# Two graph layers on one core: gathered tiles keyed by seven receivers instead of eight, and 84 sender chunks instead of 89

## The chip, the cores and the metric

The kernel runs on one core of a Trainium2 chip. The metric is the device time of one execution in microseconds. Five engines matter: PE (TensorE), DVE (VectorE), ACT (ScalarE), POOL (GpSimd, which here issues the gathers) and SP (SyncE, which issues the plain transfers).

## The reference, cut to what matters

There are 6250 nodes with 64 features, and 200,000 edges, sorted by receiver. Each edge has a sender `src`, a receiver `dst`, and a relation: one of 16 in layer 0, one of 32 in layer 1. In both layers the features are normalised and passed through a ReLU, each edge's sender row is multiplied by its relation's 64x64 matrix, and the products are summed at the receiver.

```
h = relu(layernorm(x));  x = x + segment_sum(h[src] @ weight[type16], dst)
h = relu(layernorm(x))
agg[v, r] = sum of h[src] over edges with dst v and type32 r
x = x + (sum over r of agg[v, r] @ (coeff @ basis)[r]) / max(in_degree, 1) + h @ self_weight + bias
```

The kernel uses the second form in both layers: first it sums the sender rows by (receiver, relation), then it multiplies by the relation's matrix.

## The kernel before, in words

The edges are cut into 56 blocks of 3584. Two thirds of a block, two groups of ten tiles of 128 edges, are **gathered**; the last 1024 edges, eight tiles, are **sorted** by sender. One round of the main loop, here called a turn, handles one block; the loops are written per engine, with registers that say which block is next and how often a block must be repeated. A block is repeated when its receivers or senders do not fit the windows below.

**Gathered groups.** POOL issues one indirect DMA per tile (line 566, `gather_group`), which fetches 128 rows of the table (three bf16 parts of each feature row) into `gath`. It issues ten for group 0 and ten for group 1 in each turn, each group after PE has finished the tiles that used the same buffer (`gather_again`, waits on `s_tiles` and `s_idx`). DVE compares each edge's key, its receiver counted from the tile's first receiver times the number of relations plus the relation, with a row of all keys, and so builds a one-hot matrix (`build_hots`, line 1237, two per group). The row has `NW` receivers times the relations: KEYS = 128 columns in layer 0 and 256 in layer 1. PE multiplies (`tiles`, line 872): `gath` is stationary, the one-hot matrix moves, COLS = 128 columns at a time, three parts, in layer 1 two halves side by side in the array. ACT copies the sums to `agg` (line 722). PE then runs `relations` (line 884), 16 fp32 products whose stationary operand is `agg` with 10 tiles x NW = 80 columns. DVE copies the result `y` (line 1312), PE spreads its 80 rows over 128 receivers with `slothot` (`slots`, line 894), and DVE adds that to `accT` (line 1325).

**Sorted tiles.** Because the 1024 edges are sorted by sender modulo 50, each of the eight tiles needs only a chunk of the table's 50 columns, listed in `CHUNKS`: together 89. An edge outside its tile's chunk would be taken in another turn. DVE builds a one-hot matrix per tile and column (`send`, line 1266, two instructions per tile), PE picks the rows out of `h3` in SBUF (`pick`, line 904, one matmul per column of the chunk, 192 columns moving), ACT copies them (line 732), and PE scatters them by key (`scatter`, line 920; in layer 0 also line 925), with keys from DVE (lines 1277 and 1279). At the end of the block there are relation products in `block_relations` (line 934), and DVE adds them (`add_block`, line 1343).

**Order.** PE's order in a turn: tiles of group 0, picks 0 and 1, relations of group 0, scatter 0, pick 2, slots of group 0, then scatter and pick in turns up to scatter 7, tiles of group 1, relations of group 1 between the halves of the block's relations, slots of group 1. DVE has its own order, written out in the loop's body, from `next_send(3)` to `add_block`; the next turn's register work (`Turn.look`, line 375) comes behind it.

Before the loop there is a setup, in which DVE finds how many windows of NW receivers a tile needs (line 1084) and sorts each block's last 1024 edges.

Of the kernel before, what the change touches and what calls it, by code (L numbers as in the profile page):

```python
# [5 lines left out]
def two_layer_gnn_kernel(nc, x, src, dst, type16, type32, weight0, basis, coeff, self_weight, bias, out):  # L6


    f32, i32, bf16, i16 = mybir.dt.float32, mybir.dt.int32, mybir.dt.bfloat16, mybir.dt.int16
    ALU, ACT, AX = mybir.AluOpType, mybir.ActivationFunctionType, mybir.AxisListType  # L10

    N, D = x.shape
# [3 lines left out]
    P = 128  # L16
# [9 lines left out]
    G = 2 * B  # L26
    GT = 10
    GE = GT * P
    ST = 8
    SE = ST * P  # L30
    assert 2 * GE + SE == BLK
    LASTS = E - (B - 1) * BLK - 2 * GE
    assert 0 < LASTS <= SE and B <= 64
    NW = 8
    GN = GT * NW
    KEYS = [NW * R[l] for l in range(2)]
    COLS = 128
    HALVES = [KEYS[l] // COLS for l in range(2)]
    RC = COLS // NW
    M = [D1, D]  # L40
# [16 lines left out]
    assert SB == [1, 2]  # L57
    PASS = SN * R[1]
    DEEP = 3
    CHUNKS = [(0, 9), (4, 15), (10, 22), (16, 28), (22, 34), (28, 40), (34, 46), (41, 50)]  # L60
    MAXC = max(c1 - c0 for c0, c1 in CHUNKS)
    HOME = 41
    assert all(CHUNKS[(t * HOME) >> 8][0] <= t < CHUNKS[(t * HOME) >> 8][1] for t in range(TT))
    MAXS = ST * ((N - 1) // SN + 1)
    SBITS = 11
    MAXP = max(MAXS, (N - 1) // NW + 1)
    assert MAXP < 1 << SBITS
    SR = 64
    SP2 = SR + B
    SPADS = 8 if LASTS < SE else 3  # L70
    SPAN = P
    MAXW = (N - 1) // NW + 1
    MAXV = (N - 1) // SPAN + 1
    VBITS = MAXV.bit_length()
    ROW = 224
    DP = D + 2
    NO_EDGE = -1000000
# [9 lines left out]
    with ctx:  # L87
        def sb(name, shape, dt=f32):
            return ctx.enter_context(nc.sbuf_tensor(name, shape, dt))
# [4 lines left out]
        def sems(name):  # L94
# [18 lines left out]
        gath = sb("gath", [P, 2, GT, ROW], bf16)  # L113
        idx = sb("idx", [P, 2, GT], i32)
        onehot = sb("onehot", [P, 2, GE])
        agg = sb("agg", [P, RC, GT, NW])
        iotaK = [sb(f"iotaK{l}", [P, HALVES[l], RC, NW], bf16) for l in range(2)]
        keyw = sb("keyw", [P, 2, GT, 8], bf16)
        iotaS = sb("iotaS", [P, SPAN])
# [16 lines left out]
        gi = sb("gi", [P, 2], i32)  # L136
        gj = sb("gj", [P, 2], i32)
        lane = sb("lane", [P, 1], i32)
        lane8i = sb("lane8i", [P, 1], i32)
        lane8 = sb("lane8", [P, 1])  # L140
# [35 lines left out]
        WA, WB, WS, WT, TOTAL = 0, 1, 2, 4, 6  # L176
        SBASE, SPASS = range(2)
        CODE, NODE = 3, 0
        agg_i = agg[:, :, :, :].rearrange("p r c n -> p (r c n)")[:, 0:SE].bitcast(i32)

        flat = swork[:, :, :].rearrange("p a e -> p (a e)")
        srcB = flat[:, 0:SE]
# [7 lines left out]
        assert at + SE // 2 <= 5 * SE  # L190


        nat = [onehot[0:G, 0, :], agg[0:G, :, :, :].rearrange("p r c n -> p (r c n)"), onehot[0:G, 1, :],
               natx[0:G, :]]
        nat_i = [t.bitcast(i32) for t in nat]
        SRC, DST, T16, T32 = range(4)
# [393 lines left out]
        def _(act):  # L590
# [54 lines left out]
            for l in range(2):  # L645
# [71 lines left out]
                def take_tiles(q, b):  # L717
                    for u, (c0, c1) in enumerate(UNIT):
                        if u == 0:
# [3 lines left out]
                                             .rearrange("p r c n -> p c r n"),  # L723
                                             ps[0:MP[l], BANKS[u], 0:(c1 - c0) * COLS]
                                             .rearrange("p (c r n) -> p c r n", c=c1 - c0, r=RC),
# [30 lines left out]
        def _(pe):  # L756
# [85 lines left out]
            for l in range(2):  # L842
# [17 lines left out]
                def tiles(q, b):  # L860
                    for c in range(GT):
# [8 lines left out]
                        for part in range(3):  # L870
                            for half in range(HALVES[l]):
                                last = nc.tensor.matmul(ps[half * D:half * D + M[l], BANKS[u], i * COLS:(i + 1) * COLS],  # L872
                                                        gath[:, b, c, part * DP:part * DP + M[l]],
# [96 lines left out]
        def _(dve):  # L970
# [90 lines left out]
            setup = Chain(dve, s_setup)  # L1061
# [8 lines left out]
            def keys(l, a):  # L1070
# [9 lines left out]
            setup.step(nc.vector.tensor_reduce(out=gi[0:G, 0:1], in_=tmax[0:G, :], axis=AX.X, op=ALU.max))  # L1080
            setup.step(nc.vector.tensor_tensor(gi[0:G, 1:2], gm[0:G, GMAX:GMAX + 1], gm[0:G, GMIN:GMIN + 1],
                                               ALU.subtract))
            for j, n in enumerate((NW, SPAN)):
                setup.step(nc.vector.tensor_scalar(gj[0:G, j:j + 1], gi[0:G, j:j + 1], n.bit_length() - 1, None,
                                                   ALU.arith_shift_right))
            nc.vector.tensor_scalar(gm[0:G, GW:GV + 1], gj[0:G, :], 1.0, None, ALU.add).then_inc(s_gm, 1)
            keys(1, T32)

            dve.wait_ge(s_lane, 1)
            setup.step(nc.vector.tensor_scalar(lane8i[:, :], lane[:, :], NW - 1, None, ALU.bitwise_and))  # L1090
            setup.step(nc.vector.tensor_copy(lane8[:, :], lane8i[:, :]))
            dve.wait_ge(s_tminps, 1)
            nc.vector.tensor_copy(tminT[:, 0:G], ps_rel).then_inc(s_tminT, 1)
            dve.wait_ge(s_rowps, 1)
# [368 lines left out]
```

## Time and profile before

| | us |
|---|---|
| median of 3 runs | 3209.22 (3206.52 to 3215.46) |
| the profiled execution, its own time | 3207.13 |
| its span, first to last instruction | 3205.4 |
| busy: PE, PE weight loads, DVE, POOL, ACT | 2898.1, 2474.4, 2090.1, 2339.0, 871.3 |
| granted TensorE clock, mean | 0.960 |

Busy time leaves out register, branch, semaphore and DMA-issuing instructions. A group's row gives its count, busy time, the mean length of one, then the idle time of its engine right before its instructions and what ended it; "issue" means that the engine waited for nothing that the profile shows. Lengths of matmuls overlap, so their mean is longer than their spacing. The setup takes the first 165 us or so, layer 0 runs to about 1620 us, and layer 1's loop from about 1680 us to the end.

### The profile page before, as it was taken

The numbers are of one execution on the slowest core, as the hardware profiler recorded it, in microseconds if no ns is written. First come the engines' busy times: TensorE is split into PE (matmuls) and PEld (weight loads), VectorE is DVE, ScalarE is ACT, GpSimd is POOL, SyncE is SP. The second block draws the span as 40 slices with busy tenths as digits, with TensorE's granted clock in tenths as the row PEclk, the third lists the DMA queues.
The fourth block names the chain that finished last, engine by engine and source line by source line (L and its number), as shares of the span: only waits on it lengthen the run. The fifth ranks groups of instructions, "written<-read, shape, count | busy, mean of one in ns | idle before, by whom it ended". The sixth has DMA issues, their size and how long they took to land.

```text
span 3205.4 us, 112008 instructions
## 1 busy us (share of the span) xinstructions
PE 2898.1 (90%) x39355; PEld 2474.4 (77%) x39356; DVE 2090.1 (65%) x5790; ACT 871.3 (27%) x2138; POOL 2339.0 (73%) x2300
## 2 busy tenths in 40 slices
PE   3099999999999999999959999999999999999998
PEld 3087777777888777778758888888888888888887
DVE  8866656666666666666676666666666666666666
ACT  2022222222222222222222222222222222222222
POOL 5077777777777777777747777777777777777774
PEclk9999989999999999999969999999999999999999
DMA  4022222222222222222212222222222222222222
GB/s 124 13 62 58 58 58 58 58 59 59 63 60 58 58 58 59 58 58 59 58 59 58 57 57 58 57 57 57 57 58 57 58 57 57 55 54 56 57 57 58
DMA packets 94254, 187.17 MB, mean 58 GB/s; under 512 B 40720, under 2 KB 40726, under 8 KB 94080
## 3 DMA queue, kind: packets, MB, share of 16 engines
q0 software_dynamic: 71680, 113.68, 17.6%
q1 hardware_dynamic: 22555, 73.25, 6.9%
q8 instruction: 10, 0.16, 0.0%
q14 instruction: 9, 0.07, 0.0%
HBM read 179.65 MB, written 7.13 MB: 58 GB/s over the span
## 4 chain that ended last, share of the span: by engine, by line
PE 66%; DVE 9%; issue 9%; DVEq 7%; POOL 5%; DMA 3%; ACT 1%; SPq 0%; POOLq 0%; ACTq 0%
PE ps L904 23%; PE ps L920 17%; PE ps L884 10%; PE ps L872 9%; POOL gath L566 5%; PE ps L934 4%; DVEq L375 3%; DMA gath<-table,idx 2%; DVE swork L1266 2%; PE ps L894 2%; PE ps L925 1%; DVE swork L1130 1%; DVE swork L1131 1%; DVEq L357 1%; DVEq L1336 1%
## 5 line engine op out<-in xcount | busy, mean ns | idle before, releaser
L566 POOL DMA_INDIRECT gath<-table,idx x2240 | 2305.6, 1029 | 814.9 <-issue 657.7
L1266 DVE TENSOR_TENSOR swork<-swork,iotaT 128x768 bf16<-128x768 bf16 (+2 forms) x1804 | 852.7, 522 | 429.3 <-PE ps L904 233.3
L904 PE MATMUL ps<-h,swork 128*128 128x192 bf16 x9968 | 993.9, 250 | 1.1 <-DVE swork L1266 1.1
L904 PEld LDWEIGHTS ps<-h,swork 128*128 128x128 bf16 x9968 | 816.1, 99 | 95.3 <-issue 75.8
L920 PE MATMUL ps<-skeyhot,swork 128*64 128x288 bf16 x8064 | 655.4, 291 | 12.1 <-issue 11.8
L732 ACT ACTIVATE swork<-ps 128x192 bf16<-128x192 f32 x896 | 296.0, 330 | 1345.2 <-PE ps L904 1336.8
L884 PE MATMUL ps<-W,agg 65*80 65x65 f32 (+1 forms) x7168 | 562.5, 237 | 4.0
L872 PE MATMUL ps<-onehot,gath 128*64 128x128 bf16 (+1 forms) x10080 | 475.9, 229 | 97.0 <-DMA gath<-table,idx 59.3
L884 PEld LDWEIGHTS ps<-W,agg 65*80 65x80 f32 (+1 forms) x7168 | 534.9, 153 | 19.9 <-issue 10.1
L872 PEld LDWEIGHTS ps<-onehot,gath 128*64 128x64 bf16 (+1 forms) x10080 | 437.3, 117 | 134.9 <-issue 111.5
L722 ACT ACTIVATE agg<-ps 128x384 f32<-128x384 f32 (+3 forms) x672 | 334.4, 524 | 686.2 <-PE ps L872 456.4
L920 PEld LDWEIGHTS ps<-skeyhot,swork 128*64 128x64 bf16 x8064 | 389.2, 109 | 151.6 <-issue 121.5
L1279 DVE TENSOR_SCALAR skeyhot<-siotaK,skeys 128x576 bf16<-128x576 int16 (+1 forms) x902 | 414.6, 464 | 134.4 <-PE ps L920 132.5
L1237 DVE TENSOR_TENSOR onehot<-iotaK,keyw 128x640 bf16<-128x640 bf16 (+1 forms) x456 | 289.0, 655 | 29.3
L1325 DVE TENSOR_TENSOR accT<-accT,ps 65x128 f32 (+1 forms) x224 | 63.2, 282 | 231.8 <-PE ps L894 231.8
L934 PE MATMUL ps<-swork,W 128*64 128x36 f32 x2688 | 198.3, 228 | 0.0
L934 PEld LDWEIGHTS ps<-swork,W 128*64 128x64 f32 x2688 | 175.4, 139 | 12.6
L1277 DVE TENSOR_SCALAR nhot<-siotaN,snodes 128x36 bf16<-128x36 int16 x451 | 122.9, 272 | 84.7 <-PE ps L925 84.1
L894 PE MATMUL ps<-slothot,y 80*65 80x128 f32 (+1 forms) x448 | 95.7, 296 | 46.8 <-DVE y L1312 46.8
L710 ACT ACTIVATE swork<-swork,first 128x1024 bf16<-128x1024 int32 x114 | 130.5, 1144 | 13.2 <-DMA swork<-sorted_src 13.1
L925 PEld LDWEIGHTS ps<-nhot,ones 128*1 128x1 bf16 x448 | 35.4, 79 | 101.2 <-issue 101.2
L750 ACT ACTIVATE swork<-ps 128x288 f32<-128x288 f32 x168 | 62.9, 409 | 119.2 <-PE ps L920 70.9
(178 smaller groups left out, 901.9 us busy)
## 6 DMA issues: line engine op xcount, KB each, us to landing
swork<-sorted_src SPq DMA_DIRECT2D x114, 512.0 KB
gath<-table,idx POOLq DMA_INDIRECT x2240, 2.5
table<-h SPq DMA_DIRECT2D x10, 495.0 KB, 4.0
out_x<-h SPq DMA_DIRECT2D x5, 280.0 KB
xs<-in_x SPq DMA_DIRECT2D x1, 960.0 KB
onehot<-in_src SPq DMA_DIRECT2D x2, 275.0 KB
agg<-in_dst SPq DMA_DIRECT2D x2, 275.0 KB
onehot<-in_edge_type SPq DMA_DIRECT2D x2, 275.0 KB
```

Of the source, the lines that this page charges most:

```text
L566: nc.gpsimd.indirect_dma_start(out=gath[:, b, c, 0:3 * DP], out_offset=None, in_=table[l], in_offset=bass.IndirectOffsetOnAxis(ap=idx[:, b ...
L722: nc.scalar.activation(agg[0:MP[l], :, c0:c1, :] .rearrange("p r c n -> p c r n"), ps[0:MP[l], BANKS[u], 0:(c1 - c0) * COLS] .rearrange("p ...
L732: nc.scalar.activation(picked[:, j % 2, :], ps_pick[j % 2], ACT.Copy).then_inc(s_picked[l], 1)
L872: last = nc.tensor.matmul(ps[half * D:half * D + M[l], BANKS[u], i * COLS:(i + 1) * COLS], gath[:, b, c, part * DP:part * DP + M[l]], hot_ ...
L884: last = nc.tensor.matmul(ps_y[l], agg[0:MP[l], r, :, :].rearrange("i c n -> i (c n)"), W[l][:, r, :], start=(r == 0), stop=(r == RC - 1))
L894: nc.tensor.matmul(ps_acc[l], y[:, 0:M[l]], slothot[:, :], start=True, stop=True)\
L904: last = nc.tensor.matmul(ps_pick[j % 2], sends[:, j % DEEP, t - c0, :], h3[:, t, :, 0:D], start=(t == c0), stop=(t == c1 - 1))
L920: last = nc.tensor.matmul(ps_S[k][half * D:(half + 1) * D, :], picked[:, j % 2, part * D:(part + 1) * D], skeyhot[:, j % DEEP, at:at + SCOLS],
L934: last = nc.tensor.matmul(ps_so, W2[l][:, r, :], aggS[:, r * SN:(r + 1) * SN], start=(r == 0), stop=(r == HR[l] - 1))
L1237: nc.vector.tensor_tensor(hot_v[l][b][:, cs, :].rearrange("p c (k e) -> p c k e", e=8), iotaK[l][:, :, :, :].rearrange("p h r n -> p (h r n)")
L1266: piece = nc.vector.tensor_tensor(sends[:, j % DEEP, t0 - c0:t1 - c0, :].rearrange("p t (k e) -> p t k e", e=8), offset[:, j * P:(j + 1) * ...
L1279: nc.vector.tensor_scalar(skeyhot[:, j % DEEP, 0:SKEYS[l]], siotaK[l][:, :, :].rearrange("p r n -> p (r n)"), skeys[:, j:j + 1], None, ALU ...
```

## The change

`NW` becomes 7. The keys of a gathered tile shrink to 112 and 224 columns, COLS to 112 (16 x NW, so that there are still 16 relation products per group), the stationary operand of these products to 70 columns, and `slot`, `slothot` and `y` to 70 rows. Division by eight, a shift or a mask, becomes a multiplication and a shift. Five chunks lose one column each (tiles 0, 2, 5, 6 and 7). The limits `MAXP` and `MAXW` follow. `agg` becomes a view of a buffer that keeps its size, as the setup uses it too.

```diff
-    NW = 8
+    NW = 7
     GN = GT * NW
     KEYS = [NW * R[l] for l in range(2)]
-    COLS = 128
+    COLS = 16 * NW
...
-    CHUNKS = [(0, 9), (4, 15), (10, 22), (16, 28), (22, 34), (28, 40), (34, 46), (41, 50)]
+    CHUNKS = [(0, 8), (4, 15), (10, 21), (16, 28), (22, 34), (29, 40), (35, 46), (42, 50)]
...
-    MAXP = max(MAXS, (N - 1) // NW + 1)
+    MAXP = max(MAXS, (N - 1) // NW + 2)
...
-    MAXW = (N - 1) // NW + 1
...
+    SEVENTH, SEVENTH_BITS = 2341, 14
+    assert all(n * SEVENTH >> SEVENTH_BITS >= n // NW for n in range(N)) and N * SEVENTH < 1 << 24
+    MAXW = ((N - 1) * SEVENTH >> SEVENTH_BITS) + 1
+    assert all(n * 37 >> 8 == n // NW for n in range(GN))
...
-        agg = sb("agg", [P, RC, GT, NW])
+        aggs = sb("aggs", [P, GE])
+        agg = aggs[:, 0:RC * GN].rearrange("p (r c n) -> p r c n", r=RC, n=NW)
...
-            for j, n in enumerate((NW, SPAN)):
-                setup.step(nc.vector.tensor_scalar(gj[0:G, j:j + 1], gi[0:G, j:j + 1], n.bit_length() - 1, None,
+            setup.step(nc.vector.tensor_scalar(gi[0:G, 0:1], gi[0:G, 0:1], SEVENTH, None, ALU.mult))
+            for j, bits in enumerate((SEVENTH_BITS, SPAN.bit_length() - 1)):
+                setup.step(nc.vector.tensor_scalar(gj[0:G, j:j + 1], gi[0:G, j:j + 1], bits, None,
                                                    ALU.arith_shift_right))
...
-            setup.step(nc.vector.tensor_scalar(lane8i[:, :], lane[:, :], NW - 1, None, ALU.bitwise_and))
-            setup.step(nc.vector.tensor_copy(lane8[:, :], lane8i[:, :]))
+            setup.step(nc.vector.tensor_scalar(lane8i[:, :], lane[:, :], 37, None, ALU.mult))
+            setup.step(nc.vector.tensor_scalar(lane8i[:, :], lane8i[:, :], 8, None, ALU.arith_shift_right))
+            setup.step(nc.vector.scalar_tensor_tensor(lane8[:, :], lane8i[:, :], float(-NW), lane[:, :],
+                                                      ALU.mult, ALU.add))
```

## Rows read from the trace of the kernel before

**Rows 1.** the page's part 1: busy time, share, instructions.

```profile
PE 2898.1 (90%) x39355; PEld 2474.4 (77%) x39356; DVE 2090.1 (65%) x5790; ACT 871.3 (27%) x2138; POOL 2339.0 (73%) x2300
```

**Rows 2.** groups by form, layer 0, 400 to 1400 us, columns as part 5.

```profile
L566 POOL DMA_INDIRECT gath<-table,idx x764 | 767.5, 1005 | 233.6 <-issue 225.8 <-PE ps L872 5.8 <-ACT idx L654 2.0
...
L1266 DVE TENSOR_TENSOR swork<-swork,iotaT 128x768 bf16<-128x768 bf16 x422 | 215.5, 553 | 143.7 <-PE ps L904 134.1 <-issue 9.5
...
L1279 DVE TENSOR_SCALAR skeyhot<-siotaK,skeys 128x576 bf16<-128x576 int16 x308 | 119.9, 389 | 0.0
...
L1237 DVE TENSOR_TENSOR onehot<-iotaK,keyw 128x640 bf16<-128x640 bf16 x153 | 71.9, 490 | 9.9
L1266 DVE TENSOR_TENSOR swork<-swork,iotaT 128x640 bf16<-128x640 bf16 x115 | 55.9, 486 | 3.7
...
L1266 DVE TENSOR_TENSOR swork<-swork,iotaT 128x512 bf16<-128x512 bf16 x77 | 32.1, 416 | 0.0
```

**Rows 3.** groups by form, layer 1, 2000 to 3000 us.

```profile
L566 POOL DMA_INDIRECT gath<-table,idx x740 | 775.2, 1048 | 225.5 <-issue 215.2 <-PE ps L872 10.4
...
L884 PEld LDWEIGHTS ps<-W,agg 128*80 128x80 f32 x2368 | 175.2, 152 | 4.5
L1279 DVE TENSOR_SCALAR skeyhot<-siotaK,skeys 128x1152 bf16<-128x1152 int16 x296 | 155.5, 535 | 88.7 <-PE ps L920 87.4
...
L1237 DVE TENSOR_TENSOR onehot<-iotaK,keyw 128x1280 bf16<-128x1280 bf16 x148 | 118.5, 821 | 9.7
...
L934 PEld LDWEIGHTS ps<-swork,W 128*64 128x64 f32 x1174 | 74.2, 138 | 2.5
```

**Rows 4.** waits, of 250 to 1590 us, then 1720 to 3090 us.

```profile
PE ps L872 <- DMA gath<-table,idx: 42.9, 32, 2.7
...
PE ps L894 <- DVE y L1312: 39.5, 50, 0.8
```

**Rows 5.** the chain in layer 0: start us, us, what.

```profile
1017.80 2.49 DMA gath<-table,idx
```

**Rows 6.** the chain in layer 1.

```profile
2016.78 1.11 PE ps L904 x12
...
2018.75 0.86 PE ps L904 x9
...
2048.23 1.68 PE ps L872 x60
...
2050.81 2.44 PE ps L884 x32
...
2054.30 0.26 PE ps L894 x2
...
2063.41 0.43 PE ps L894 x2
```

**Rows 7.** POOL by turns: stretch, us, busy (gathers), clock, DMA share, GB/s.

```profile
928.23:953.69 25.46, 19.36 (x20) 0.93 0.26 60
...
1031.70:1059.69 27.99, 21.89 (x20) 1.00 0.23 55
...
1085.16:1111.02 25.86, 19.76 (x20) 0.87 0.26 60
...
2310.78:2337.85 27.07, 20.98 (x20) 1.00 0.23 57
...
2391.94:2418.95 27.01, 20.92 (x20) 1.00 0.25 57
```

**Rows 8.** timeline, layer 1: start us, us, engine, line, count, idle before.

```profile
2213.44 1.56 DVE L1237 TENSOR_TENSOR onehot<-iotaK,keyw 128x1280 bf16<-128x1280 bf16 x2
2213.59 1.49 POOL L566 DMA_INDIRECT gath<-table,idx  x1 [0.30 <-issue]
...
2216.63 0.94 POOL L566 DMA_INDIRECT gath<-table,idx  x1 [0.30 <-issue]
```

**Rows 9.** line 1084: duration ns min/median/max, first and last start us.

```profile
L1084 DVE TENSOR_SCALAR gj<-gi x2: 154/154/154, 43.6 to 43.7; 112x1 int32<-112x1 int32 x2
```

More of the change, by code:

```diff
@@ L178, in two_layer_gnn_kernel @@
         CODE, NODE = 3, 0
-        agg_i = agg[:, :, :, :].rearrange("p r c n -> p (r c n)")[:, 0:SE].bitcast(i32)
+        agg_i = aggs[:, 0:SE].bitcast(i32)
         flat = swork[:, :, :].rearrange("p a e -> p (a e)")
@@ L190, in two_layer_gnn_kernel @@
         assert at + SE // 2 <= 5 * SE
-        nat = [onehot[0:G, 0, :], agg[0:G, :, :, :].rearrange("p r c n -> p (r c n)"), onehot[0:G, 1, :],
+        nat = [onehot[0:G, 0, :], aggs[0:G, :], onehot[0:G, 1, :],
                natx[0:G, :]]
```

## The prediction

> **What bounds the kernel now.** I read the page first, then the by-form table of groups and the table of waits of each layer, then the gathers turn by turn, and at last the chain and the timeline of single turns.
>
> The page invites a wrong reading: PE is busy 90% of the span and POOL 73% [rows 1], so everything taken from PE would seem to come off the time. The by-form table of layer 0 says otherwise. In its 1000 us there are 764 gathers with 767.5 us of busy time and 233.6 us of idle time before them [rows 2]. Together that is the whole stretch: POOL issues gathers without a break, each 1.005 us long after a gap of 0.306 us. The 73% is only this gap not being counted. Twenty gathers make a turn, so POOL needs 20 x 1.311 = 26.2 us for one, and POOL itself hardly ever waits. It is PE that waits: 42.9 us in 32 waits for gathered rows [rows 4], and the chain of a layer 0 turn passes through the gather and 2.49 us of DMA before PE may go on [rows 5]. Layer 0 runs at POOL's pace.
>
> In layer 1 there are 740 gathers in 1000 us, 775.2 + 225.5 us [rows 3]: again no break, 27.05 us a turn. But here PE never waits for a gather, and the chain runs through PE and then DVE: picks, the second group's tiles, its relations, the slot product, and from there 9 us of DVE work and DVE's register arithmetic until PE's next slot product [rows 6]. So in layer 1 both run at the same pace, within 0.06 us in each of four turns [rows 7]. Two engines with separate work do not agree so well by chance. What couples them is in the timeline: a gather takes 0.94 us when it is left alone, but 1.49 us when a VectorE TENSOR_TENSOR is running as it starts [rows 8]. That DVE group began at 2213.44, holds two operations of 0.82 us, and the first ended 0.67 us after the gather's start; the gather was 0.55 us longer. A gather that starts under such a DVE operation thus ends later by what is left of it, less 0.12 us. A blocked gather is set to DVE's time again, and DVE follows PE; so POOL can be held to PE's turn while both look busy.
>
> **POOL's price of a turn.** Unstretched it is 20 x (0.94 + 0.306) = 24.9 us. The stretch is 20 x (1.005 - 0.94) = 1.30 us in layer 0 and 20 x (1.048 - 0.94) = 2.16 us in layer 1. If gathers started at random times, a DVE operation of length d, counted once a turn T, would add 20 x (d - 0.12)^2 / 2 / T. A turn has 16 pieces of L1266 (11 of 768, 3 of 640, 2 of 512 elements), 4 of L1237 and 8 of L1279. With the means of layer 0 [rows 2] the squares sum to 1.320 + 0.274 + 0.290 = 1.884, so 1.44 us for T = 26.2, where 1.30 is measured (0.90 of it). With those of layer 1 [rows 3] for L1237 and L1279, 1.320 + 0.983 + 0.689 = 2.992 gives 2.21 us, where 2.16 is measured (0.98). The formula holds well enough to price a shorter DVE operation.
>
> The Trainium skill, "SBUF — State Buffer", section "Who interferes with whom", says that tensor_tensor with both inputs in SBUF contends with a GpSimd instruction's reads, but infers that it leaves descriptor generation alone. By the second half a gather would never be stretched by L1266 or L1237; the 1.49 us row [rows 8] differs, and the trace decides. By that half the floor would be 24.9 us; this is rival B.
>
> **The change part by part.**
> First, what must not change: the number of turns. I counted on the arrays that the reference draws: of the 1120 gathered tiles none spans more than seven receivers (one spans seven), and no edge of a sorted tile lies outside its chunks, old or new. Both versions therefore run 56 turns a layer.
>
> Tiles (L872): same count, 112 instead of 128 moving columns. The price per column: a pick of 12 chunks takes 1.11 us on the chain and one of 9 takes 0.86 [rows 6], 0.083 us for 192 columns, 0.434 ns each. Sixty matmuls in 30 pairs by 128 x 0.434 ns are 1.67 us, and the row shows 1.68 [rows 6], so columns set it: 0.21 us less per group. From the other side 0, if the weight loads beneath (64 columns, untouched) are as long. I take 0.21.
> The skill, "TensorE: Matmul & The Clock Gate", section "LDWEIGHTS (loading the stationary operand)", gives columns / 1.2 ns for a load. An estimate by that page is 53 ns for 64 columns, so the pair could shrink from 56 to 53 ns only, 0.07 us per group. No row here separates the two.
>
> Relations (L884): the stationary operand has 70 columns instead of 80. Weight loads of 80 columns take 152 ns and of 64 columns 138 ns [rows 3], 0.9 ns a column; busy time per load, 74 against 63 ns, says 0.7. Loads fill this group, so 10 columns by about 0.75 ns by 32 is 0.24 us per group, at least 0, at most 0.28.
> Picks (L904): 5 of 89 matmuls go, 5 x 0.083 = 0.42 us per turn; 3 of them lie in the picks of tiles 5 to 7, which are on layer 1's chain, 2 in picks 0 and 2.
> ACT's evictions shrink by an eighth; they were never the last to be waited for on layer 1's chain, worth nothing.
> Setup: DVE has two more tiny operations (one shift more, one multiplication more) at 0.154 us each [rows 9], +0.3 us, ahead of the sort.
>
> PE in layer 0 has 2 x (0.21 + 0.24) + 0.42 = 1.32 us less per turn. It already waits for gathers; it will wait 1.32 us more. Worth nothing there except in the drain.
> In layer 1 the chain loses 0.21 + 0.24 + 3 x 0.083 = 0.70 us. The rest (first tiles, first relations, two picks) only lengthens PE's wait for y, 39.5 us in 50 turns now [rows 4]. The PE and DVE chain would run a turn in 27.05 - 0.70 = 26.35 us.
>
> But POOL must follow, and its 24.9 us stay. What it gains is stretch: L1266 pieces become 8 of 768, 4 of 640 and 4 of 512, and the squares fall from 1.320 to 1.193. L1237 shrinks by an eighth: 640 elements take 0.490 us and 1280 take 0.821 [rows 2, 3], so 560 should take 0.449 and 1120 0.738; its squares fall by 0.058 in layer 0 and 0.219 in layer 1. L1279 is untouched. Layer 0: 1.699 x 20 / 26.1 x 0.90 = 1.18 us, 0.12 less. Layer 1: 2.646 x 20 / 26.8 x 0.98 = 1.93 us, 0.23 less, giving 26.85 us. That is above 26.35: POOL becomes the bound of layer 1 too, PE starts to wait for gathers there, and two thirds of what the chain saved is lost.
>
> Sum: layer 0, 55 x 0.12 = 6.6 us; layer 1, 55 x 0.23 = 12.7 us; the drains of both layers behind the last gather, where PE's work counts, 2 us; setup -0.3. In all 21 us off the profiled execution's 3207.1, so 3186. The median of the runs shown is 2.1 us above that execution: 3188 us.
>
> The unknown is the stretch. It depends on where the gathers fall against DVE's operations, and the change moves DVE. Single turns of layer 0 have 19.36 to 21.89 us of gathers [rows 7], a stretch of 0.56 to 3.09 us. For a mean over a layer I allow 0.9 to 1.6 in layer 0 (-22 to +16 us), and in layer 1 from 1.43, where the chain takes over (-39), to 2.6 (+24). The ends together are 3146 and 3245.
>
> **The rivals.**
> A: POOL is no floor anywhere. Then PE's 1.32 us come in full in layer 0 (73 us), 0.70 in layer 1 (39 us), 2 of drain: 3095 us. Against it is that PE waits for gathers now; chance 0.03.
> B: in layer 1 the gathers fall favourably, or stretch only because PE is slow, and the chain's 26.35 us are reached: 39 + 7 + 2, 3162 us. For it: POOL locked exactly to PE there, and in single turns of layer 0 the stretch does go to 0.56. Chance 0.15.
> C: the forecast, 3176 to 3200 on its own; 0.46.
> D: the gathers find as much DVE work under them as before, since the same number of DVE operations blocks them; only the drains gain: 3207 us. Chance 0.22.
> E, slower: in layer 1 POOL, no longer held to PE's turn, settles so that more gathers start under the long L1237 pair. One more such hit per turn costs up to 0.55 us [rows 8]; at 2.6 us of stretch the layer loses 24 us, 3226 us with layer 0's gain and the drain. It is slower from a stretch of 2.32 us a turn on (2.16 + 9/55). For it: a turn of layer 0 ran 27.99 us this way [rows 7]. Against: means have kept near the random value in both layers. An added turn (27 us) would belong here too, and the count excludes it. Chance 0.14.
>
> **How the numbers follow.** Range: from a little under B to a little under E, 3152 to 3218. A measurement here tells 0.3%, 10 us, from no change. Faster: A, B and all but a sliver of C, 0.62. Same: D and that sliver, 0.24. Slower: E, 0.14.
>
> **What would show it.** POOL in layer 1 still without a break, with gathers of mean 1.036 us; PE's waits for gathers appearing in layer 1 where there are none; about 26.85 us a turn there and 26.1 in layer 0; the granted clock in layer 1, now 1.00 throughout, dipping as it does in layer 0 (0.87 to 1.00 a turn [rows 7]) where PE waits. L872 at 1.46 us per group of 60, L884 near 2.2. I am wrong if layer 1's turn is 26.4 or less (B), or if the mean gather there is over 1.05 us (D, E), or if either layer's gathers show idle gaps (A).

## The result and the profile after

The median went from 3207.87 us (3203.79 to 3215.46, 4 executions beside it) to 3153.81 us (3144.92 to 3159.16, 4 executions): ratio 0.983, 95% interval 0.9813 to 0.9847. That is 54 us or 1.7% faster, where 21 us were forecast. The profiled execution took 3154.24 us, its span is 3152.5 us.

First, fifty turns of each layer in one row each, before and then after. Columns: window in us from the span's start, its length in us, busy time of the gathers in it (count), granted clock, DMA share, GB/s.

```profile
230.31:1538.40 1308.09, 1002.84 (x1000) 0.93 0.25 59
1752.14:3104.54 1352.40, 1047.61 (x1000) 1.00 0.24 57
```

```profile
231.25:1525.49 1294.24, 989.83 (x999) 0.95 0.25 59
1736.73:3053.91 1317.18, 1012.08 (x1000) 1.00 0.25 58
```

The length of the window is what to read: a turn of layer 0 went from 1308.09 / 50 = 26.16 to 25.88 us, one of layer 1 from 27.05 to 26.34 us. Over 55 turns this is 15.2 + 38.7 = 53.9 us (0.277 and 0.704 us a turn), against 52.9 us between the two profiled executions; setup, drains and the change of layer together gave nothing. The rival named B, that layer 1 reaches its chain's 26.35 us, is what happened there, and layer 0 gained more than twice the 0.12 us forecast. Layer 0's figure is a mean over uneven turns: in the changed kernel single ones take 24.1 us (775.17 to 799.25) and 30.2 us (719.46 to 749.62).

The page's part 1 answers to [rows 1]:

```profile
PE 2749.9 (87%) x38795; PEld 2315.1 (73%) x38796; DVE 2027.1 (64%) x5792; ACT 838.2 (27%) x2138; POOL 2285.5 (72%) x2300
```

PE gave up 148 us of busy time and the span 53. The rest is in its waits, of 250 to 1570 us and of 1710 to 3040 us (us in total, times, longest), which answer to [rows 4]:

```profile
PE ps L876 <- DMA gath<-table,idx: 96.8, 42, 3.2
...
PE ps L898 <- DVE y L1319: 55.9, 50, 1.2
```

In layer 0 PE waits 54 us more for gathered rows, 1.06 us a turn: the 1.32 us of work taken from it, less the 0.28 us by which the turn got shorter, as the prediction had it. In layer 1 its wait for y grew from 0.8 to some 1.1 us a turn, and from 1710 to 3040 us its waits for gathers were 0.2 us in all. The expected wait for gathers isn't there.

The gathers by form, 400 to 1400 us and 2000 to 3000 us, answer to [rows 2] and [rows 3]:

```profile
L570 POOL DMA_INDIRECT gath<-table,idx x774 | 765.3, 989 | 235.9 <-issue 229.8 <-PE ps L876 4.3 <-ACT idx L658 1.8
...
L570 POOL DMA_INDIRECT gath<-table,idx x761 | 770.5, 1012 | 232.2 <-issue 220.6 <-PE ps L876 11.6
```

Busy and idle time still fill each 1000 us, with the same gap of 0.305 us: POOL issues without a break in both layers. What fell is the mean gather: 1005 to 989 ns, and 1048 to 1012 ns where 1036 was forecast. The stretch of a layer 1 turn, what its 20 gathers take beyond 0.94 us each, is 20 x (1.012 - 0.94) = 1.44 us, down from 2.16.

The chain in layer 1, one turn of it, answers to [rows 6] (start us, us, what):

```profile
2025.21 1.48 PE ps L876 x60
2026.69 0.91 PE ps L938 x16
2027.60 2.17 PE ps L888 x32
...
2037.19 1.01 DVE swork L1273 x2
...
2039.97 0.43 PE ps L898 x2
```

Sixty matmuls of L876 take 1.48 us (1.68 before), 32 of L888 take 2.17 (2.44), and this chain is what sets the turn still.

### The profile page after: what moved, and what is told of

Same layout as the page of the kernel before. It is cut to its first block, busy times and chain, and to the rows that moved or that the text cites. A ratio compares the mean times of both kernels' runs of the same rounds, so it can differ in the third digit from the quotient of the medians.

```text
span 3152.5 us, 110890 instructions
## 1 busy us (share of the span) xinstructions
PE 2749.9 (87%) x38795; PEld 2315.1 (73%) x38796; DVE 2027.1 (64%) x5792; ACT 838.2 (27%) x2138; POOL 2285.5 (72%) x2300
## 4 chain that ended last, share of the span: by engine, by line
PE 61%; DVE 10%; issue 10%; DVEq 9%; POOL 5%; DMA 4%; ACT 1%; ACTq 0%; SPq 0%; POOLq 0%
PE ps L908 22%; PE ps L924 17%; PE ps L888 8%; PE ps L876 5%; POOL gath L570 5%; PE ps L938 4%; DVEq L379 4%; DMA gath<-table,idx 3%; DVE swork L1273 3%; PE ps L898 2%; PE ps L929 1%; DVE swork L1137 1%; DVE swork L1138 1%; DVEq L361 1%; DVEq L1343 1%
## 5 line engine op out<-in xcount | busy, mean ns | idle before, releaser
L570 POOL DMA_INDIRECT gath<-table,idx x2240 | 2251.9, 1005 | 817.3 <-issue 655.8
L1273 DVE TENSOR_TENSOR swork<-swork,iotaT 128x768 bf16<-128x768 bf16 (+2 forms) x1804 | 819.1, 503 | 452.3 <-PE ps L908 228.4
L876 PE MATMUL ps<-onehot,gath 128*64 128x112 bf16 (+1 forms) x10080 | 403.1, 216 | 161.8 <-DMA gath<-table,idx 112.4
L888 PE MATMUL ps<-W,aggs 65*70 65x65 f32 (+1 forms) x7168 | 512.5, 232 | 3.2
L876 PEld LDWEIGHTS ps<-onehot,gath 128*64 128x64 bf16 (+1 forms) x10080 | 359.8, 112 | 206.9 <-issue 181.4
L1286 DVE TENSOR_SCALAR skeyhot<-siotaK,skeys 128x576 bf16<-128x576 int16 (+1 forms) x902 | 421.3, 472 | 137.2 <-PE ps L924 131.5
L888 PEld LDWEIGHTS ps<-W,aggs 65*70 65x70 f32 (+1 forms) x7168 | 486.7, 147 | 17.8 <-issue 9.3
L726 ACT ACTIVATE aggs<-ps 128x336 f32<-128x336 f32 (+3 forms) x672 | 309.2, 505 | 674.7 <-PE ps L876 673.1
L1244 DVE TENSOR_TENSOR onehot<-iotaK,keyw 128x560 bf16<-128x560 bf16 (+1 forms) x456 | 260.0, 592 | 29.3
L898 PE MATMUL ps<-slothot,y 70*65 70x128 f32 (+1 forms) x448 | 94.4, 293 | 77.3 <-DVE y L1319 77.3
L898 PEld LDWEIGHTS ps<-slothot,y 70*65 70x65 f32 (+1 forms) x448 | 45.2, 138 | 95.5 <-issue 93.0
```

Of the source, the lines that this page charges most:

```text
L570: nc.gpsimd.indirect_dma_start(out=gath[:, b, c, 0:3 * DP], out_offset=None, in_=table[l], in_offset=bass.IndirectOffsetOnAxis(ap=idx[:, b ...
L726: nc.scalar.activation(agg[0:MP[l], :, c0:c1, :] .rearrange("p r c n -> p c r n"), ps[0:MP[l], BANKS[u], 0:(c1 - c0) * COLS] .rearrange("p ...
L888: last = nc.tensor.matmul(ps_y[l], agg[0:MP[l], r, :, :].rearrange("i c n -> i (c n)"), W[l][:, r, :], start=(r == 0), stop=(r == RC - 1))
L898: nc.tensor.matmul(ps_acc[l], y[:, 0:M[l]], slothot[:, :], start=True, stop=True)\
L1244: nc.vector.tensor_tensor(hot_v[l][b][:, cs, :].rearrange("p c (k e) -> p c k e", e=8), iotaK[l][:, :, :, :].rearrange("p h r n -> p (h r n)")
L1273: piece = nc.vector.tensor_tensor(sends[:, j % DEEP, t0 - c0:t1 - c0, :].rearrange("p t (k e) -> p t k e", e=8), offset[:, j * P:(j + 1) * ...
```

## The experiments

Two theories are tested. **F** is the forecast's ("random starts" in the expectations): POOL has a mean stretch of its own and paces layer 1. **L** ("chain" or "lock") says that in layer 1 the chain of PE and DVE paces, and the stretch of the gathers takes up whatever time is left, because the same gathers are held by the same DVE operations in each turn.

**e1, the chunks alone** (`NW` stays 8).

```diff
-    NW = 7
+    NW = 8
-    COLS = 16 * NW
+    COLS = 128
```

> Only the 84 chunks, eight receivers kept. Theory 'chain': a turn of layer 1 is as long as its chain of PE and DVE work, and the gathers' stretch only fills what that leaves over 24.9 us. Three of the five picks that shrink lie on the chain: 27.05 - 0.25 = 26.80 us a turn in layer 1, with a stretch of about 1.85 us. Rival 'random starts' (the prediction's): POOL has a floor given by the DVE operations' lengths, (1.193 + 0.983 + 0.689) x 20 / 26.95 x 0.98 = 2.08 us of stretch, 27.0 us a turn. Layer 0 is at POOL's pace by both, 26.0 to 26.2 us. In all, chain: about 3188 us; rival: about 3200 us.

Measured 3178.67 us (3170.89 to 3185.90), ratio 0.9908 [0.9889, 0.9927]. Fifty turns of layer 1:

```profile
1744.76:3084.15 1339.39, 1034.64 (x1001) 1.00 0.24 57
```

Layer 1's turn is 26.79 us, 0.26 below before: the three columns on the chain, 3 x 0.083 = 0.25 us. A theory that moves only the chain gives this turn to 0.01 us; F had 27.0. The median is 9 us below the 3188 of the chain theory, but the profiled execution, 3185.90 us, was the slowest of the four.

**e2, seven receivers alone** (chunks as before).

```diff
-    CHUNKS = [(0, 8), (4, 15), (10, 21), (16, 28), (22, 34), (29, 40), (35, 46), (42, 50)]
+    CHUNKS = [(0, 9), (4, 15), (10, 22), (16, 28), (22, 34), (28, 40), (34, 46), (41, 50)]
```

> Only the seven receivers, the 89 chunks of before. Theory 'chain': layer 1 loses 0.21 (tiles of the second group) + 0.24 us (its relations) a turn, 26.60 us, stretch 1.65. Rival 'random starts': (1.320 + 0.764 + 0.689) x 20 / 26.9 x 0.98 = 2.02, 26.95 us a turn. With the first part's run it also says whether the two gains add up (0.25 + 0.45 = 0.70). Layer 0 by both 26.0 to 26.2 us. In all, chain: about 3178 us; rival: about 3198 us.

Measured 3217.76 us (3214.47 to 3222.31), ratio 1.0038 [1.0024, 1.0053]: 0.4% slower than before, with less work on PE and DVE, and neither theory had that. Two turns of layer 1, and PE's wait for gathers of 2000 to 3000 us:

```profile
1828.44:1857.75 29.31, 22.33 (x23) 0.94 0.25 56
1857.75:1884.30 26.55, 20.74 (x20) 1.00 0.25 58
```

```profile
PE ps L876 <- DMA gath<-table,idx: 42.8, 23, 2.7
```

Most turns run near the chain's 27.05 - 0.47 = 26.58 us, but every few turns the gathers arrive late and one turn takes 29.3 us. The clock of that turn is 0.94, so its 2.8 us hold both PE's wait (up to 2.7 us) and slower matmuls behind it. The lock isn't a law: it holds or slips. The mean is 27.28 us.

**e5 and e6, which half of the change acts where.** e5 has PE's side of the change, and DVE builds its one-hots as wide as before (columns that no matmul reads). e6 has DVE's side, and PE repeats matmuls until it works as long as before.

```diff
@@ e5, cut to three places @@
+    WIDE = 128
-        iotaK = [sb(f"iotaK{l}", [P, HALVES[l], RC, NW], bf16) for l in range(2)]
+        iotaK = [sb(f"iotaK{l}", [P, HALVES[l], WIDE], bf16) for l in range(2)]
-                    c0, c1 = CHUNKS[j]
+                    c0, c1 = BUILT[j]
@@ e6, two of three places @@
+                    for _ in range(2):
+                        nc.tensor.matmul(ps_y[l], agg[0:MP[l], 0, :, :].rearrange("i c n -> i (c n)"),
+                                         W[l][:, 0, :], start=True, stop=True)
+                    for _ in range(j in (0, 2, 5, 6, 7)):
+                        nc.tensor.matmul(ps_pick[j % 2], sends[:, j % DEEP, 0, :], h3[:, c0, :, 0:D],
+                                         start=True, stop=True)
```

> The changed kernel with PE's work as changed (112 columns, 70-column relations, 84 picks) and DVE's as before: key one-hots of 128 and 256 columns are built, PE reads 112 and 224 of them, and 89 chunks are built, PE picks from 84. Theory 'lock': in layer 1 the chain of 26.35 us a turn still holds if the gathers fall on DVE's operations in a pattern whose stretch can be as low as 1.4 us; if they don't, the layer runs at POOL's pace and that is worse than before, 26.6 to 27.5 us a turn, as with the seven receivers alone (27.26). Theory 'random starts': 24.9 + 2.16 = 27.05 us a turn, layer 0 back at 26.2. If layer 1 is at 26.35 nevertheless, DVE's shorter operations had no part in the gain there.

> The changed kernel with DVE's work as changed, and PE's lengthened again by repeated matmuls whose result is overwritten: one per shrunk chunk, two fp32 products per relation group, four column products per group (in layer 1 four pairs), together 0.7 us on layer 1's chain and 1.3 us a turn. Theory 'lock': layer 1 returns to about 27.05 us a turn, POOL again without a break, and the stretch rises from 1.39 to 2.1 us though no DVE operation is longer than in the changed kernel: the stretch is what the chain leaves. Theory 'random starts': the stretch is set by DVE's operations, 1.4 to 1.9 us, and POOL has idle time of 0.2 us or more a turn. Layer 0, which is at POOL's pace: about 25.9 to 26.1 us a turn by both.

e5: ten executions, four at 3171 to 3178 us and six at 3205 to 3226 us, median 3205.88, ratio 0.995 [0.9914, 0.9987]. The profiled one took 3177.68. e6: 3192.48 us (3191.35 to 3197.17), ratio 0.9944 [0.9927, 0.9960]. Fifty turns of each layer, e5 and then e6:

```profile
231.51:1546.35 1314.84, 1010.26 (x1000) 0.93 0.25 59
1757.57:3077.58 1320.01, 1015.17 (x1001) 1.00 0.25 58
```

```profile
230.63:1528.34 1297.71, 992.29 (x998) 0.96 0.25 59
1739.13:3090.05 1350.92, 1046.09 (x1000) 1.00 0.24 57
```

Layer 1: with PE shortened and DVE not, 26.40 us; with DVE shortened and PE not, 27.02 us. With the profiles read here PE's half gives 0.65 of the 0.70 us and DVE's half 0.03, and the mean gather follows whichever turn results (1.015 and 1.046 us), even though e5's DVE operations are as long as before. F had 27.05 us for e5, and idle time of POOL for e6, which shows none (775.1 + 225.9 us in 1000). That is L, and F is out for these kernels. PE's half alone doesn't hold its gain in every execution, though: six of e5's ten are near the time before (e11 and e12 look into them). Layer 0 is the other way round: 26.30 us with DVE as before, 25.95 with DVE as changed. Its gain is DVE's shorter operations, as forecast, but 0.2 to 0.3 us of it.

**e8, a third chain length** (0.34 us more on PE per group).

```diff
+                    for _ in range(1):
+                        nc.tensor.matmul(ps_y[l], agg[0:MP[l], 0, :, :].rearrange("i c n -> i (c n)"),
+                                         W[l][:, 0, :], start=True, stop=True)
```

(with four more products per half in `tiles`, for the first tile of each group)

> The changed kernel with 0.34 us more PE work per group (one fp32 product and four column products repeated, no pick), so the chain of layer 1 is 26.69 us. Theory 'lock': a turn of 26.69 us, POOL without a break, stretch 1.73, if the gathers stay locked; the seven receivers alone, with a chain of 26.6, lost the lock and ran 27.26 us, so this asks whether the chain's length or DVE's pattern of chunks loses it. By the length this kernel too should be at 27.0 or more; by the pattern at 26.69.

Measured 3168.41 us (two executions, 3166.74 and 3170.08), ratio 0.9865 [0.9845, 0.9884]:

```profile
1736.83:3069.05 1332.22, 1027.38 (x1001) 1.00 0.24 58
```

Layer 1 at 26.64 us with gathers of 1.027 us, between after and before. Busy plus gap, 20 x (1.027 + 0.305), is 26.64 us: POOL is full at any of these turn lengths, because its stretch is what gives. Nor is it the length of the chain alone that makes e2 slip: e2's 26.58 us lies between the changed kernel's 26.34 and this one's 26.64, and both of these hold. How the stretch gives, two successive turns of the changed kernel show (timeline of POOL, gathers over 1.0 us):

```profile
2025.26 1.26 POOL L570 DMA_INDIRECT gath<-table,idx  x1 [0.30 <-issue]
2026.82 1.13 POOL L570 DMA_INDIRECT gath<-table,idx  x1 [0.30 <-PE ps L876]
2028.25 1.41 POOL L570 DMA_INDIRECT gath<-table,idx  x1 [0.30 <-issue]
...
2051.60 1.26 POOL L570 DMA_INDIRECT gath<-table,idx  x1 [0.30 <-issue]
2053.16 1.13 POOL L570 DMA_INDIRECT gath<-table,idx  x1 [0.30 <-PE ps L876]
2054.59 1.41 POOL L570 DMA_INDIRECT gath<-table,idx  x1 [0.31 <-issue]
```

and the DVE operations that were running as the first and the third of them started:

```profile
2025.16 0.54 DVE L1273 TENSOR_TENSOR swork<-swork,iotaT 128x768 bf16<-128x768 bf16 x1
2028.10 1.39 DVE L1244 TENSOR_TENSOR onehot<-iotaK,keyw 128x1120 bf16<-128x1120 bf16 x2
```

The same gathers are held for the same times, 26.34 us apart. L1244's first operation (0.74 us) ended 0.59 us after the gather's start, so 0.94 + 0.59 - 0.12 = 1.41 us, as the row says; L1273's ended 0.44 us after the first gather's start, and 0.94 + 0.44 - 0.12 = 1.26 us. The 1.13 us of the second the rule doesn't give (L1273 had 0.15 us left).

From 2000 to 3000 us of the changed kernel 216 gathers started with 0.2 us or more left of an operation of L1273, L1244 or L1286. The 185 that started over 0.04 us into it all took what the rule says to 0.03 us, under L1286's TENSOR_SCALAR too. The other 31 weren't held: the one that started at 2036.20, 0.01 us after L1273's at 2036.19, took 0.94 us. By the rule a gather that comes 0.1 us early is held 0.1 us longer by the same operation, which would put POOL back in step every turn; this last step is inferred, no run moves a gather by itself.

Another explanation would be that POOL waits until PE has released the buffer (`gather_again`). The rows speak against it: the gap before the gather whose releaser is PE is the same 0.30 us as before the others, and it is the gathers that get longer or shorter, not the gaps.

**e4, is POOL the bound of layer 0?** Nine gathers per group instead of ten (the tenth tile's rows are never fetched anew, and PE counts one landing less).

```diff
-                    gather_group(b, GT)
+                    gather_group(b, GT - 1)
```

> The changed kernel, but from the second turn on POOL gathers nine tiles of each group, not ten; the tenth keeps the rows of the first turn, so a twentieth of the edges is summed with wrong sender rows. PE, ACT and DVE do the same work. Both theories: layer 0 is at POOL's pace, so it falls from 25.9 us a turn to what PE needs, 24.1 us (its turns without a wait for gathers), 99 us in all. In layer 1, theory 'chain': nothing, 26.35 us a turn, since the chain sets it, and the stretch plus POOL's idle time grow by the 2.5 us of the two gathers. If POOL had any share in layer 1's 26.35 us, that turn would fall too. In all, chain: about 3055 us.

Measured 3112.21 us, ratio 0.9704 [0.9688, 0.9720]:

```profile
227.86:1437.30 1209.44, 914.60 (x900) 0.97 0.25 59
1642.80:3008.78 1365.98, 897.81 (x900) 0.96 0.22 53
```

Layer 0: 24.19 us a turn, 1.7 us less, and PE's waits for gathers are gone from it. POOL is the bound of the changed kernel's layer 0, and PE alone would be near 24.2. The total misses the 3055 us expected, because layer 1, where nothing was expected, got slower: 27.32 us with POOL often idle, and not by a wait for gathers. Its turns come in two lengths, and the granted clock tells them apart:

```profile
2243.72:2271.58 27.86, 18.31 (x18) 0.94 0.22 52
2271.58:2297.89 26.31, 18.01 (x18) 1.00 0.23 55
```

Two ways to lose the chain's pace, then: late gathers (e2) and TensorE's clock (e4).

**e7, a much shorter chain** (in layer 1 the second group multiplies 8 of its 16 relations).

```diff
-                    for r in range(RC):
+                    for r in range(RC if l == 0 or b == 0 else RC // 2):
```

> The changed kernel without half of the relation products of the second group in layer 1 (8 of 16; that group's sums are wrong), which lie on the chain: 16 matmuls at 0.068 us, 1.1 us, so the chain would be 25.25 us. It asks where POOL's own floor in layer 1 is. Theory 'lock': no longer reachable, since the stretch would have to be 0.3 us; the layer goes to POOL's pace, near the 26.17 us of the kernel that copies y first, if the floor is about the same in another pattern; 25.8 to 27.3 us a turn, PE waiting for gathers. Theory 'random starts': 26.8 us. A turn longer than 26.35 would show that less PE work can make a slower kernel.

Measured 3179.11 us (two executions, 3173.29 and 3184.93), ratio 0.9898 [0.9874, 0.9922]: 25 us slower than the changed kernel, with 2.17 / 2 = 1.1 us less work on the chain. Two of three successive pairs of turns (between them 54.70 us) and the wait, 2000 to 3000 us:

```profile
2217.44:2269.23 51.79, 47.35 (x777) 40.51 (x771) 33.08 (x89) 14.50 (x39) 39.89 (x40) 1.00 0.25 58
...
2323.93:2379.51 55.58, 49.61 (x777) 42.57 (x771) 33.70 (x90) 14.49 (x39) 43.07 (x42) 0.94 0.25 56
```

```profile
PE ps L876 <- DMA gath<-table,idx: 43.9, 26, 2.7
```

(The busy times are PE's, its weight loads', DVE's, ACT's and POOL's.) Here F's kind of layer appears: PE waits for gathers, pairs of turns at 25.9 to 27.8 us a turn, the clock dips. From 2000 to 3000 us a gather takes 1.037 us, so the mean turn is 20 x (1.037 + 0.305) = 26.84 us, which is what F's formula gives. That is no proof of the formula: e3 below has the same DVE operations, another order of them, and 26.14 us. So POOL does have a floor in layer 1; it lies below 26.34 us when the gathers fall well, and well above when they don't.

**e9, the comparisons in shorter pieces** (thirds for halves in `send`, four operations for two in `build_hots`). By the prediction's formula with squared lengths this takes a quarter of layer 0's stretch away (1.70 to 1.28).

```diff
-                    half = (c1 - c0 + 1) // 2
+                    third = (c1 - c0 + 2) // 3
```

> The changed kernel with the same DVE comparisons in shorter instructions: each chunk in three pieces, not two, each key one-hot of five tiles in pieces of three and two tiles. DVE's total work grows by the instructions' fixed cost. If a gather is held up by the single DVE instruction that runs as it starts, the stretch falls with the squares of the lengths: estimated from the groups of before, from 1.70 to 1.28 in layer 0, so the measured 0.96 us a turn to about 0.72, and layer 0, at POOL's pace, to 25.65 us a turn (-13 us in all). In layer 1 the chain sets the turn: 26.35 plus the cost of about three more instructions on the chain, 0.06 us each by the groups of before, 26.5 us (+8 us). In all about 3150 us. If the total of DVE's busy time held POOL up, layer 0 would get slower, 26.0 us or more.

Measured 3174.40 us (3166.84 to 3186.51), ratio 0.9894 [0.9863, 0.9925], 21 us slower than the changed kernel:

```profile
228.17:1535.34 1307.17, 1001.50 (x999) 0.93 0.23 59
```

Layer 0 has gathers of 1.0025 us, longer than the 0.991 it set out to lower, and 26.14 us a turn where 25.65 was expected. The formula of random starts failed as a rule for design. I have no formula in its place.

**e11 and e12, what divides e5's executions.** The kernel of e5 twice more, one profiled execution each.

> The same kernel as the run with DVE's work as before, for one more profile: its ten executions fell into two groups, 3171 to 3178 us and 3205 to 3226 us. The profiled one was of the first, with layer 1 at 26.40 us a turn, every turn alike. Theory 'lock or slip': an execution of the second group has the same layer 0 (26.3 us a turn) and a layer 1 at POOL's pace, turns of unequal length with a mean of 26.9 to 27.4 us, and PE waiting for gathers. If it is layer 0 that differs, the theory is wrong.

> Once more the same kernel, since six of ten executions were of the slower group and one profile may miss it. Expected as in the run before this one.

3208.84 and 3189.77 us. e12 shows the passage from the one behaviour to the other, turn by turn (gathers, clock):

```profile
1926.34:1954.32 27.98, 20.84 (x21) 0.94 0.21 55
1954.32:1980.77 26.45, 17.86 (x18) 1.00 0.20 52
1980.77:2007.17 26.40, 20.30 (x21) 1.00 0.22 58
```

and inside a long turn PE (timeline, then its busy time in two single microseconds):

```profile
1857.49 0.43 PE L905 MATMUL ps<-slothot,y 70*64 70x128 f32 x2 [1.49 <-DVE y L1326]
1858.12 1.28 PE L931 MATMUL ps<-skeyhot,swork 128*64 128x288 bf16 x12 [0.20 <-issue]
1859.33 2.10 PE L915 MATMUL ps<-h,swork 128*128 128x192 bf16 x12
```

```profile
1858.00:1859.00 1.00, 0.88 (x12) 0.77 0.14 32
1859.00:1860.00 1.00, 1.00 (x9) 0.50 0.22 51
```

PE waited 1.49 us for y; then the granted clock fell to its lower level, 1.2 of 2.4 GHz, a pick of 12 took 2.10 us instead of 1.18, and the turn was 1.55 us longer. In e4, in e11 up to its 39th turn and in the first ten of e12 (the first turns of a loop left out) that wait is 1.38 to 1.55 us, and 59 of 99 turns are long. In the later turns of e11 and e12, the profiled e5 and the changed kernel it is at most 1.33 us, and none is long. What makes the wait one or the other in the same kernel, the runs don't tell. I had put e5's long executions down to gathers out of step; that is wrong, in e11 POOL even waited for its indices (27.8 us of 1000).

**e13, e14 and e15, the wait for y filled** with 18 small products, 1.0 us in all, into an unused bank, in e5, e2 and the changed kernel.

```diff
+                    for _ in range(18 if l == 1 else 0):
+                        nc.tensor.matmul(ps[0:M[l], 0, 0:2 * D], h3[:, 0, 0, 0:M[l]], h3[:, 0, 0:2, 0:D], start=True, stop=True)
                     slots(q, 0, spans[0])
```

> e5 with 18 more small products into an unused bank in layer 1, 55.8 ns each by the spacing seen, about 1.0 us, right before the slot product of each group, where TensorE otherwise waits for y (up to 1.5 us, the wait shrinks by as much as is filled). Theory G (in layer 1 the slow executions of e5 come from TensorE's clock falling after that wait): no stretch of layer 1 at half clock, each turn 26.40 us, and all executions at 3171 to 3180. Theory H (they come from gathers that fall out of step): the filler changes nothing for the gathers; executions stay divided, some at 3205 or above.

> e2 with the same filler. Its layer 1 has both: TensorE waits of 1.45 and 2.7 us for gathers, and stretches at half clock. Theory G (the clock after the wait for y starts it): layer 1 goes to its chain's 26.60 us a turn, 3178 to 3185 us. Theory H (late gathers come first, the clock falls because of the waits for them): still 27.1 to 27.3 us a turn, waits for gathers and half-clock stretches remain, 3210 to 3222 us.

> The changed kernel with the same filler. Its clock does not fall in layer 1 and TensorE's wait for y is idle time beside VectorE's chain, so both theories: 26.34 us a turn in layer 1 if the filler fits the wait (1.14 us), 3150 to 3158 us. If the filler runs over the end of that wait, each turn is longer by the overrun, up to 0.2 us, 3165 us at most. A lower time would say that even here the wait had a price.

In the expectations theory G is that the clock falls after this wait, and H that late gathers come first. e13: 3175.60 us, all four executions at 3173 to 3183, ratio 0.9888 [0.9871, 0.9905]. Fifty turns of layer 1, and PE's timeline with the filler in the place of the wait:

```profile
1754.26:3074.67 1320.41, 1015.49 (x1000) 1.00 0.25 58
```

```profile
2003.15 1.09 PE L915 MATMUL ps<-h,swork 128*128 128x192 bf16 x11
2004.17 1.19 PE L967 MATMUL ps<-h 128*64 128x128 bf16 x18
2005.39 0.43 PE L905 MATMUL ps<-slothot,y 70*64 70x128 f32 x2
```

The added work brought the median from e5's 3205.88 to 3175.60 us, and none of the four executions is a long one (six of ten were): G. e14: 3201.34 us (3193.07 to 3219.38), ratio 0.9962 [0.9948, 0.9976], and in its layer 1

```profile
1756.42:3112.18 1355.76, 1051.36 (x999) 1.00 0.25 57
```

```profile
PE ps L876 <- DMA gath<-table,idx: 25.7, 21, 1.5
```

27.12 us a turn with the clock at 1.00 and waits for gathers left: in this profile e2's loss is late gathers. Both theories miss the median, which is 16 us below e2's (G had 3178 to 3185, H 3210 to 3222), so the clock had a share on top; the profiled execution, 3215.52 us, is one of the two slowest of seven, and doesn't show how large. e15: 3158.14 us (3151.54 to 3174.72), ratio 0.9845 [0.9814, 0.9876], layer 1 at 26.36 us. The filler costs the changed kernel nothing in the profiled execution; the one execution at 3174.72 is over the 3165 expected, and why is open.

**e3 and e10, y copied first.** In DVE's order the copy of y stands behind the next group's keys and one-hots. e3 takes it first; e10 is e3 with the pieces of e9.

```diff
+                    take_y(q, 0)
...
-                    take_y(q, 0)
```

> The changed kernel, with DVE copying y of the first group before it builds the next key one-hots, not behind them. Same instructions, one moved. In layer 1 PE waits 57.0 us in 51 turns for that copy, 1.1 us each, and it is on the chain. Theory 'chain' without any floor of POOL: 26.35 - 1.1 = 25.2 us a turn in layer 1, in all about 3095 us. Theory 'chain' with a floor at the lowest stretch that layer 0's turns show (0.4 to 1.0): 25.3 to 25.9 us a turn, 3100 to 3130 us, and PE begins to wait for gathers in layer 1. Rival 'random starts': POOL needs 24.9 + 1.93 us, a turn gets no shorter than 26.35 and may get longer, up to 26.85: 3154 to 3181 us.

> y copied first, and DVE's comparisons in the shorter pieces. With y first, layer 1 left its chain (25.2 us) and ran at POOL's pace, 26.17 us a turn with 1.22 us of stretch. Theory 'lock or slip': at POOL's pace the shorter pieces are worth what they are worth in layer 0, a quarter of the stretch: 25.85 us a turn in layer 1 and 25.7 in layer 0, in all about 3105 us. If pieces don't matter, 3140 us as with y first alone.

e3: 3140.01 us (3135.87 to 3148.67), ratio 0.9791 [0.9775, 0.9807], the best of the kernels that leave nothing out, though none of the three ranges expected holds it. e10: 3172.28 us (3164.14 to 3190.88), 0.9894 [0.9852, 0.9936], 32 us above e3 where 35 below was expected: the shorter pieces lose here too. e3's fifty turns, and its wait in layer 1:

```profile
226.62:1530.77 1304.15, 998.76 (x1003) 0.92 0.25 59
1740.74:3047.64 1306.90, 1002.40 (x999) 0.99 0.25 59
```

```profile
PE ps L876 <- DMA gath<-table,idx: 47.3, 32, 2.8
```

With the chain shortened past the gathers (25.2 us was expected of it), POOL paces layer 1 too, at 26.14 us, and the clock dips there (0.99). The 26.85 us that I had computed for a layer 1 paced by POOL is 0.7 too high for this order of DVE's work, and right for e7's.

## Why the prediction was wrong

- **What bounds each layer**: right. e4 shows POOL for layer 0, e5 and e6 show PE's chain for layer 1.
- **The prices on the chain**: right. L872 was to give 0.21 us and gave 0.20 (1.68 to 1.48); L884 was to give 0.24 and gave 0.27 (2.44 to 2.17); three pick columns 0.25, measured 0.26 in e1. The sum of 0.70 us a turn stands against 0.704 measured. The Trainium skill, "TensorE: Matmul & The Clock Gate", section "LDWEIGHTS (loading the stationary operand)", had led to an estimate of 53 ns a pair for L872; 1.48 / 30 = 49 ns were measured, so the moving columns priced this group.
- **L1237's length**: 0.738 us forecast for 1120 elements, 0.739 in the by-form rows of after.
- **The failed step: "POOL must follow ... Layer 1: ... 1.93 us ... That is above 26.35: POOL becomes the bound of layer 1 too."** I used a mean over random starts as a floor. While the layer is in step the starts aren't random: each turn the same DVE operations hold the same gathers, so the stretch is set by the turn (2.16, 1.44 and 1.74 us for turns of 27.05, 26.34 and 26.64), not the turn by the stretch. The agreement of the formula with 2.16 us (0.98) was no evidence, since POOL had to come to 27.05 us there whatever the formula said. I had written the lock down myself ("POOL can be held to PE's turn while both look busy") and gave it 0.15. This step is 0.51 us x 55 = 28 us of the 33 us missed; layer 0 is 9, and the drains take some back.
- **Layer 0's term**: right in kind, too small: 0.277 us a turn instead of 0.12, 9 us more. In the profiled executions, kernels with DVE as changed have 25.88 to 25.99 us (after, e6, e8, e15), or 26.08 with y first (e3), those with DVE as before 26.16 to 26.31 (before, e5, e11 to e13), e1 with the chunks alone 26.03. e2 and e14, which are the same in layer 0, have 26.07 and 26.27, so one profile doesn't settle a tenth. The times do: e6 is 0.56% under before, 18 us, of which its layer 1 gives 55 x 0.03 = 2, so layer 0 gave about 16 us or 0.3 a turn. Shorter operations, as many as before, were worth more here than the formula said, and the same work in more pieces (e9) less than nothing; the cause is open. The Trainium skill, "SBUF — State Buffer", section "Who interferes with whom", which infers that tensor_tensor leaves descriptor generation alone, is at odds with the 1.41 us gather under L1244.
- **The drains and the setup**: +2 and -0.3 forecast, nothing seen.
- **Rivals**: B is right in layer 1 (3162 forecast with F's layer 0, 3154 measured). The measured time lies at the low end of the range, the end that was there for B. E, the slower side, isn't what this change did, yet an outcome of its kind is real: e2, half of this change, slips out of step and is slower than before. What keeps the changed kernel in step and lets e2 slip, the runs don't tell; by e8 it isn't the length of the chain alone.
- **The signs to look for**: PE's waits for gathers and clock dips in layer 1 didn't appear; "I am wrong if layer 1's turn is 26.4 or less (B)" did.

## What to carry to other kernels

When two engines run at exactly the same pace and one of them can be delayed by the other, suspect that the one that can be stretched is the follower, and price the change by the other one's chain; the mean of the follower's delays, measured while it follows, is no floor. It is still to be asked whether the follower can keep up: e2, e3 and e7 fell out of step. Then run each half of a change by itself: halves of a gain can be losses where engines fall out of step. And look at a wait that a saving makes longer, since the engine's clock may fall behind it; filling it with needless work was a gain where the clock fell (e13) and none where it didn't (e15).

## What the runs showed of the hardware

- After a wait of TensorE of 1.38 to 1.55 us for y the granted clock fell to half in 59 of 99 turns (e4, e11, e12), which made the turn about 1.55 us longer; after one of at most 1.33 us in this place in none (the later turns of e11 and e12, e5's profile, the changed kernel). I had expected longer waits of an engine off the critical path to be free. With 18 products in the wait, 1.0 us of needless work, no long turn was left in e13's profile.
- One gather costs POOL 0.94 us and a gap of 0.305 us in every kernel here, so ten of them, 1280 rows, take 12.5 us; nothing in the study moved this price, only what DVE adds to it (a mean of 0.05 to 0.12 us a gather). A gather that starts over 0.04 us into one of DVE's bf16 comparisons ends later by what is left of it less 0.12 us (185 of 185 in the changed kernel's layer 1, 246 of 246 in e5's, 259 of 259 in e6's; 255 of 292 in the kernel before, where the rest took about 0.2 us longer still). In the changed kernel the 31 that started with such an operation, within 0.04 us, weren't held.
